# Attention probabilities transposed in row tiles of 64 queries, with paired context projections

## What was changed

The diff has four parts. The transposes are cut into row tiles of 64 queries: one half goes to bank 4, which VectorE copies, the other to bank 5, which ScalarE copies, and each copy now holds half the queries of both heads. The contraction over the 192 context features is cut into 128 + 64 in place of 96 + 96, and two K or V groups are issued as a pair whose parts of 64 rows lie in different row halves; the order of the groups changes with it. The copy out of bank 6 moves from the start of the next slot to behind the maxima of the same slot. The pieces of the normalisation for the next unit move from the last steps of a unit into its projection lump.

```diff
         qk = []
-        for c in range(L.nch):
-            qk += [("q", c, "v"), ("k", c, "a")]
-        vv = [(t, c) for t in range(TT) for c in range(0, L.NV, BANK)]
+        for c in range(0, L.nch, 2):
+            qk += [("q", c, "v"), ("q", c + 1, "v"), ("k", c, "a"), ("k", c + 1, "a")]
+        vv = [(t, c) for c in range(0, L.NV, BANK) for t in range(TT)]
...
+    def paired(self, n):
+
+        return self.L.ctx and self.groups[n][0] != "q"
+
+    def ready(self, n):
+
+        return self.n0 + (n // 2 * 2 + 2 if self.paired(n) else n + 1)
...
-    def seen(self, x):
-        return x[:, 0:len(self.tiles) * P]
+    def halves(self, bank):
+
+        return bank.rearrange("p (j i x) -> p j i x", j=2, x=64)[:, :, 0:len(self.tiles), :]
+
+    def columns(self, pT, half):
+
+        return pT.rearrange("p j (i h x) -> p j i h x", h=2, x=64)[:, :, 0:len(self.tiles), half, :]
 
 
...
                         if j == 0 and g >= 3:
-                            act.wait_ge(k.pT_ready, 2 * (g - 2))
+                            for half in range(2):
+                                act.wait_ge(k.pT_half[half], g - 2)
...
                         x = step[g - 2]
-                        act.wait_ge(k.pT_ready, 2 * (g - 2) + 2)
+                        act.wait_ge(k.pT_half[1], g - 1)
                         if g >= 4:
                             act.wait_ge(k.av_ready, g - 3)
-                        nc.scalar.activation(x.seen(k.PT[:, g % 2, 1, :]), x.seen(k.ps[:, 5, :]),
+                        nc.scalar.activation(x.columns(k.PT[:, g % 2, :, :], 1), x.halves(k.ps[:, 5, :]),
                                              ACT.Copy).then_inc(k.pT_copied_a, 1)
...
+            def group_pair(u, n):
+
+                kind, c, engine = u.groups[n]
+                L, A = u.L, u.L.at
+                out = [k.ps[:, group_bank(u, n + b), :] for b in range(2)]
+                half = [slice(64 * b, 64 * b + 64) for b in range(2)]
+                if kind == "k":
+                    w = k.w(u.layer, "wk", A)
+                    at = L.nch * P + c // 2 * P
+                    for b in range(2):
+                        nc.tensor.matmul(out[b], w[:, (c + b) * P:(c + b + 1) * P], k.cT[:, 0, :], start=True, stop=False)
+                    for b in range(2):
+                        nc.tensor.matmul(out[b], w[half[b], at:at + P], k.cT[half[b], 1, :],
+                                         start=False, stop=True).then_inc(k.prod_ready, 1)
+                else:
+                    t, c0 = c
+                    nv = min(BANK, L.NV)
+                    w = k.w(u.layer, "wv", A).rearrange("p (c n) -> p c n", c=KD)
+                    for b in range(2):
+                        nc.tensor.matmul(out[b][:, 0:nv], k.cT[:, 0, (t + b) * P:(t + b + 1) * P], w[:, 0, c0:c0 + nv],
+                                         start=True, stop=False)
+                    for b in range(2):
+                        nc.tensor.matmul(out[b][:, 0:nv], k.cT[half[b], 1, (t + b) * P:(t + b + 1) * P],
+                                         w[half[b], 1, c0:c0 + nv], start=False, stop=True).then_inc(k.prod_ready, 1)
...
-                    group(u, n)
+                    if not u.paired(n):
+                        group(u, n)
+                    elif n % 2:
+                        group_pair(u, n - 1)
...
                         a, h, c, r0, b = x.place(s, j)
-                        pe.wait_ge(k.pT_copied_a if j else k.pT_copied_v, g - 2)
+                        if j == 0:
+                            pe.wait_ge(k.pT_copied_v, g - 2)
+                            pe.wait_ge(k.pT_copied_a, g - 2)
                         for kt in range(2):
...
+                    if g >= 3:
+                        pe.wait_ge(k.pT_copied_v, g - 2)
+                        pe.wait_ge(k.pT_copied_a, g - 2)
                     for j in range(2):
-                        if g >= 3:
-                            pe.wait_ge(k.pT_copied_a if j else k.pT_copied_v, g - 2)
-                        for kt, qt in x.tiles:
-                            o = kt * S + qt * P - (P * kt if x.masked else 0)
-                            i = nc.tensor.transpose(k.ps[:, 4 + j, o:o + P],
-                                                    P_of(g - 2)[:, 2 * j + qt, kt * P:(kt + 1) * P], k.ident[:])
-                        i.then_inc(k.pT_ready, 1)
+                        for n, (kt, qt) in enumerate(x.tiles):
+                            for half in range(2):
+                                rows = slice(64 * half, 64 * half + 64)
+                                i = nc.tensor.transpose(x.halves(k.ps[:, 4 + half, :])[:, j, n, :],
+                                                        P_of(g - 2)[rows, 2 * j + qt, kt * P:(kt + 1) * P],
+                                                        k.ident[rows, rows])
+                                if (j, n) == (1, len(x.tiles) - 1):
+                                    i.then_inc(k.pT_half[half], 1)
...
+            def ahead(u, n):
+
+                if u.L.nch >= 4:
+                    return {0: (0,), 2: (1,), 4: (2,), 6: (3,)}.get(n, ())
+                return {1: (0, 1), 2: (2,), u.QK: (3,)}.get(n, ())
+
...
-                if 0 <= g - 4 < LAST:
-                    x, s = step[g - 4], g - 4 - step[g - 4].g0
-                    if x.ends(s):
-                        a, c = divmod(s // x.L.CS, x.L.NC)
-                        dve.wait_ge(k.av_ready, g - 3)
-                        nc.vector.tensor_copy(OT(x)[:, c, a * S:(a + 1) * S], k.ps[:, 6, 0:S]).then_inc(k.av_normed, 1)
...
                     setup(dve, u)
                 for n in groups:
                     if u.groups[n][2] == "v":
                         evacuate(u, n)
+                    for part in ahead(u, n):
+                        norm_part(u, part)
...
+                if 0 <= g - 3 < LAST:
+                    x, s = step[g - 3], g - 3 - step[g - 3].g0
+                    if x.ends(s):
+                        a, c = divmod(s // x.L.CS, x.L.NC)
+                        dve.wait_ge(k.av_ready, g - 2)
+                        nc.vector.tensor_copy(OT(x)[:, c, a * S:(a + 1) * S], k.ps[:, 6, 0:S]).then_inc(k.av_normed, 1)
                 if 0 <= g - 2 < LAST:
                     x = step[g - 2]
-                    dve.wait_ge(k.pT_ready, 2 * (g - 2) + 1)
+                    dve.wait_ge(k.pT_half[0], g - 1)
                     if g >= 4:
                         dve.wait_ge(k.av_ready, g - 3)
-                    nc.vector.tensor_copy(x.seen(k.PT[:, g % 2, 0, :]), x.seen(k.ps[:, 4, :])).then_inc(k.pT_copied_v, 1)
+                    nc.vector.tensor_copy(x.columns(k.PT[:, g % 2, :, :], 0), x.halves(k.ps[:, 4, :])
+                                          ).then_inc(k.pT_copied_v, 1)
                 if g in output:
...
-                if g < LAST:
-                    part = g - step[g].g1 + 8
-                    if 0 <= part < 6:
-                        norm_part(step[g], part)
+                if g < LAST and g == step[g].g0 + (step[g].L.G + 4 if step[g].L.res_h else 4):
+                    norm_part(step[g], 4)
+                    norm_part(step[g], 5)
...
+def _context(c):
+
+    c = c.reshape(NPAIR, 2 * S, DC).transpose(0, 2, 1)
+    return np.stack([c[:, 0:P], np.concatenate([c[:, P:], c[:, P:]], axis=1)], axis=2)
+
+
+def _context_keys(w):
+
+    low = w[P:].reshape(DC - P, -1, 2, P)
+    return np.concatenate([w[0:P], low.transpose(2, 0, 1, 3).reshape(P, -1)], axis=1)
+
+
+def _context_values(w):
+
+    return np.concatenate([w[0:P], np.concatenate([w[P:], w[P:]], axis=0)], axis=1)
```

More of the change, by code:

```diff
@@ L60, in __init__ @@
         nq = self.nch * P
-        for key, n in (("wq", KD * (2 * D if normed else nq)), ("wk", 0 if normed else KD * nq),
+        for key, n in (("wq", KD * (2 * D if normed else nq)),
+                       ("wk", 0 if normed else nq + nq // 2 if ctx else KD * nq),
                        ("wv", KD * self.NV), ("wo", self.NC * D),
@@ L168, in __init__ @@
         self.pT_ready = sem("pT_ready")
+        self.pT_half = [sem(f"pT_half{n}") for n in range(2)]
         self.pT_copied_v = sem("pT_copied_v")
@@ L188, in __init__ @@
         self.loop_sems = (self.ctx_in, self.stored)
-        self.loop_count = 34
+        self.loop_count = 36
         self.x_in = sem("x_in")
@@ L521, in _ @@
                         sp.wait_ge(k.prod_ready, u.n0)
-                    sp.dma_start(k.cT[0:CR, :, :], k.dram["ctxT"][u.pair]).then_inc(k.ctx_in, 16)
+                    sp.dma_start(k.cT[:], k.dram["ctxT"][u.pair]).then_inc(k.ctx_in, 16)
                 if u.pair == 0 and u.index:
@@ L558, in evacuate @@
                 src = k.ps[:, group_bank(u, n), :]
-                act.wait_ge(k.prod_ready, u.n0 + n + 1)
+                act.wait_ge(k.prod_ready, u.ready(n))
                 if kind == "k" and L.qkv_bias:
@@ L603, in group @@
                 kind, c, engine = u.groups[n]
-                L, A, kr = u.L, u.L.at, u.L.kr
```

(28 more changed lines are left out.)

## The program it belongs to

```python
q = x @ Wq                       # 8 x 256 x 256, then 16 heads of 64 (or 8 of 32, 8 of 64)
k, v = y @ Wk, y @ Wv            # y: 8 x 256 x 192
att = softmax(q_h @ k_h.T * scale, axis=-1)        # 256 queries x 256 keys for each head
x = x + concat_h(att @ v_h) @ Wo + bo
```

## Baseline

| what | before |
|---|---|
| median of three runs | 3683.01 us (3682.74 to 3683.53) |
| the profiled execution | 3683.24 us |
| its span, mean granted TensorE clock | 3681.5 us, 0.92 |
| busy PE / weight loads | 3166.7 us (86%) / 1950.5 us (53%) |
| busy DVE / ACT / POOL | 1782.1 us (48%) / 1327.5 us (36%) / 917.8 us (25%) |
| PE busy in the stretch 1104 to 1288 us | 173.3 of 184 us, granted clock 1.00 |

### One profiled run, no edit

The page is one execution under the profiler, slowest core; times in us unless marked ns, Lnnn a source line. Parts: engine busy times, 40 slices in busy tenths (PEclk is TensorE's granted clock), DMA queues, the critical chain, the costliest instruction groups (busy, mean ns, idle before and its releaser), DMA issues. The chain is left out here.

```text
span 3681.5 us, 46318 instructions
## 1 busy us (share of the span) xinstructions
PE 3166.7 (86%) x16268; PEld 1950.5 (53%) x16268; DVE 1782.1 (48%) x4590; ACT 1327.5 (36%) x4388; POOL 917.8 (25%) x775
## 2 busy tenths in 40 slices
PE   8999858878899997879999999899999998962994
PEld 4555545555455564446655555564455555541662
DVE  5666674444445454546755444336444455451002
ACT  4555423333334442326654444300333444310110
POOL 3444300000223231114433222200222233223003
PEclk9999978888999996569999999999999999976997
DMA  1000010000000000010000000220000000041112
GB/s 49 1 5 18 22 44 3 0 0 0 22 5 1 5 1 15 0 47 1 1 5 28 5 5 1 107 100 0 25 1 1 1 5 11 5 183 48 58 57 80
DMA packets 18688, 89.05 MB, mean 24 GB/s; under 512 B 2286, under 2 KB 10701, under 8 KB 15040
## 3 DMA queue, kind: packets, MB, share of 16 engines
q1 hardware_dynamic: 15424, 79.03, 5.6%
q0 software_dynamic: 3072, 7.50, 0.7%
HBM read 72.74 MB, written 14.68 MB: 24 GB/s over the span
## 5 line engine op out<-in xcount | busy, mean ns | idle before, releaser
L550 POOL TENSOR_TENSOR Pb<-Pb,rs 128x256 f32<-128x256 f32 (+1 forms) x343 | 462.6, 1359 | 1029.1 <-DVE rs L816 1028.6
L812 DVE TENSOR_REDUCE nm<-ps 128x2 f32<-128x512 f32 x768 | 516.4, 673 | 193.2 <-PE ps L675 190.4
L584 ACT ACTIVATE Pb<-ps,nm 128x256 f32<-128x256 f32 (+1 forms) x1028 | 458.7, 454 | 369.9 <-DVE nm L812 366.6
L701 PE MATMUL ps<-PT,work 128*64 128x256 f32 (+3 forms) x3072 | 388.6, 372 | 77.3 <-DVE work L801 75.1
L675 PE MATMUL ps<-work 64*128 64x256 f32 (+3 forms) x3072 | 411.3, 384 | 3.7 <-ACT Pb L584 3.7
L550 POOL TENSOR_TENSOR work<-work,rs 128x1024 f32<-128x1024 f32 (+2 forms) x169 | 228.8, 1364 | 461.4 <-DVE rs L816 461.3
L701 PEld LDWEIGHTS ps<-PT,work 128*64 128x64 f32 (+1 forms) x3072 | 177.5, 125 | 272.7 <-DVE work L801 152.8
L675 PEld LDWEIGHTS ps<-work 64*128 64x128 f32 (+1 forms) x3072 | 249.4, 185 | 136.2 <-issue 104.4
L610 PE MATMUL ps<-hT,arena 128*128 128x512 f32 x544 | 265.8, 611 | 42.8 <-ACT hT L513 36.3
L822 DVE COPY PT<-ps 128x512 f32<-128x512 f32 (+1 forms) x384 | 248.1, 646 | 96.2 <-PE ps L713 95.9
L584 ACT ACTIVATE work<-ps,nm 128x256 f32<-128x256 f32 (+1 forms) x508 | 226.9, 454 | 167.2 <-DVE nm L812 165.9
(11 more groups left out here) (291 smaller groups left out, 4263.6 us busy)
## 6 DMA issues: line engine op xcount, KB each, us to landing
work<-moe SPq DMA_DIRECT2D x10, 2048.0 KB, 26.8
arena<-moe SPq DMA_DIRECT2D x6, 2048.0 KB, 13.3
arena<-w SPq DMA_DIRECT2D x2, 4224.0 KB, 13.1
cT<-ctxT SPq DMA_DIRECT2D x16, 384.0 KB, 3.4
arena<-w SPq DMA_DIRECT2D x1, 4096.0 KB, 13.6
xb<-work SPq DMA_DIRECT2D x2, 2048.0 KB, 9.1
Pb<-xb SPq DMA_DIRECT2D x8, 512.0 KB, 4.7
arena<-w SPq DMA_DIRECT2D x2, 1282.0 KB, 5.4
```

The lines of the kernel that those rows point to most:

```text
L550: i = nc.gpsimd.tensor_tensor(x, x, inv.unsqueeze(3).to_broadcast(list(x.shape)), ALU.mult)
L584: nc.scalar.activation(P_of(g)[:, m, 0:keys], k.ps[:, 2 * (g % 2) + j, q * S:q * S + keys], ACT.Exp, bias=k.nm[:, g % 16, m:m + 1], accum_ ...
L701: i = nc.tensor.matmul(k.ps[r0:r0 + (L.VW if L.wide else L.dh), 6, q0:S], v, k.PT[:, (g - 3) % 2, j, kt * S:(kt + 1) * S - q0], start=star ...
L812: nc.vector.tensor_reduce(k.nm[:, g % 16, 2 * j:2 * j + 2], src, AX.X, ALU.max, negate=True).then_inc(k.negmax_ready, 1)
```

## Forecast, written ahead of the run

The prediction took TensorE to bound the chains where the change acts. Its terms, 60 (wait for bank 6) + 40 (transposes) + 30 (context) + 5 (normalisation), took 135 us off, giving about 3550 us, range 3460 to 3690.

## Measured

Run time went down by 4.1%.

The changed kernel takes 3533.68 us (median of four runs, 3532.70 to 3534.11), the kernel before 3683.27 us beside it. The ratio is 0.9592, with a 95% interval of 0.9575 to 0.9609: 150 us less. The profiled execution took 3533.62 us, its span 3531.9 us, the mean granted clock 0.912 (0.920 before).

The account below looks back on a forecast made before the run.

Parts of the forecast that it names:

- TensorE bounds the chains: In the chains where the change acts, time moves with TensorE's records and waits; the other engines finish in their shade.
- The wait for the copy of bank 6, 60 us off: Before the products with V, TensorE idles 75.1 us for this copy; moved behind the maxima, it saves 60 us.
- The forecast remainder: Before the products with V, a little may return as waits for the copies of PT; no size given.
- The transposes, 40 us off: If two halves cost one load, 107 ns, some 25 ns are won on each of 2,816 transposes; 40 us counted.
- The context, 30 us off: Context projections: paired halves side by side save 0.95 us a pair; 30 us counted for 44 K pairs, zero for V.
- The normalisation, 5 us off: Moving the normalisation was to give perhaps 5 us.
- The strongest way to end slower: Transposes: sixteen loads without overlap take 1.47 us, not 1.09; 134 us over 352 steps, 3817 us at worst; slower 0.22.

## Afterwards

### Why the prediction was right, and which of its terms were not

The prediction was 3550 us, and the kernel took 3533.68. The main cause is two parts of the change that need each other. With the transposes in two row halves TensorE makes two halves in 62 ns where one full tile took 109 ns, which shortens a plain unmasked step of the layers with heads of 64 from 3.12 to 2.63 us. And VectorE's new order empties the PSUM bank of the products with V (bank 6) one place earlier and takes the pieces of the normalisation out of the last steps of a unit, so that the products with V can start in that shorter step. Four measured corners show it:

| | VectorE's old order | VectorE's new order |
|---|---|---|
| full tiles | 3683 us (old context) | 3621 us (new context) |
| row tiles | 3650 us (new context), 3638 us (old) | 3534 us (new context), 3526 us (old) |

With the new context the row tiles are worth 87 us beside the new order; with the old context and the old order they are worth 45 us. The new order is worth 116 us beside the row tiles; with full tiles it brings 63 us, the new context included. So the two bring 108 us one by one and 150 us together, since both work on the same step: a shorter step leaves less time for the copy that empties the bank of the products with V, and with the row tiles in the old order TensorE waited 115 us for it.

**TensorE bounds the chains** held. Its busy time fell by 151 us, the span by 150 us, and its idle time stayed at 516 us: the 75 us of waits for bank 6 went, and about as many came before the products with V, the scores and the V projections.

**The wait for the copy of bank 6, 60 us off** was about right: with only that copy put back the kernel took 3585 us, 51 us more. The forecast remainder came too, 25 us of waits for the copies of the transposed probabilities.

**The transposes, 40 us off** was the right mechanism and too small; they measured 87 us. The step that failed was the price: a pair of halves was to cost what one load of a full transpose costs, 107 ns (0.86 us of loads over eight). It costs 62 ns. The full tile was priced too high as well: 1.09 us over eight is 136 ns, but that takes in the end of the last record, and by their starts full tiles stood 109 ns apart. At 107 ns a pair would thus have won next to nothing. The forecast took 25 ns for each, measured were 47, and the two errors partly cancelled. The trace of before showed that records in row tiles overlap: the first records of the two heads' scores began 14 ns apart, and later ones 216 ns apart in each of two lanes that ran side by side; the 142 ns that the prediction gave them was only the time divided by the count. On the page, too, the scores' 3,072 loads were busy for 249 us with a mean of 185 ns each, whose sum is 568 us: a sign of overlap. With the halves issued one after the other in place of by turns, the step of layer 6 grew from 2.71 to 3.01 us and the kernel took 3635 us (some 30 us of the loss in layer 0, where the granted clock was lower, 0.81 in the first 184 us in place of 0.93), so the gain comes from overlap and not from shorter streams alone.

On this the Trainium skill, "TensorE: Matmul & The Clock Gate", section "Why this matters for your kernels", says that matmuls in different row tiles run side by side, starting at most 4 ns apart. The trace agrees: the two halves of a transpose began within 4 ns.

**The context, 30 us off** was wrong. The records did get 51 us shorter, but with the context put back the kernel took 3526 us, so the pairs brought nothing. The prediction saw that V pairs wait for a bank and counted nothing for them; their waits (24.4 us) were more than the 16 us by which V's records got shorter, and the slot of the V lump in layer 7 took 18.34 us with pairs and 16.66 without. It missed that a lump now ends in a pair, whose copies begin only when both parts are done: the scores behind it wait another 22 us. It also took the two parts of 64 rows for one record's time, while four such records took 1.06 us where two full ones take 0.86. The K pairs, on which the 30 us rested, seem to keep a part: without the V slot a unit of layer 7 is 1.2 us shorter with the pairs. K pairs alone were not run.

**The normalisation, 5 us off** was the worst term. With all of VectorE's order put back the kernel took 3650 us, with the copy alone 3585 us: beside the old place of the copy, the pieces cost 65 us. In the old order a piece of some 1.5 us stood between two copies in the last steps of each unit, and the products with V waited behind it, 1.63 us in one slot of layer 7; all their waits for the copy came to 115 us with the pieces there and 39 us without. The prediction gave no working for the 5 us and did not ask what stands behind the pieces in VectorE's queue. What they cost behind the copy's new place was not run.

So two terms were too small and one was too large, and that the sum came within 16 us was in part luck: the terms were added as if each stood alone, while the parts need each other. Put back, the copy costs 51 us, the pieces 65 us on top of it and the tiles 87 us, 203 us in all, for a change of 150. **The strongest way to end slower**, loads of the two halves that do not overlap, did not happen: sixteen loads filled 0.57 us, not 1.47.

### What to carry to other kernels

A transpose that is cut into two row halves, issued by turns into two banks, can nearly halve TensorE's time for it (62 ns in place of 109 here); judge it from records of the same kernel that already run in row tiles, by their starts and not by means. Then look at what stands behind the shorter step: a small copy that stands behind other work of its engine can hold up the next wait, and here putting it and the normalisation back lost 116 of the 150 us. Pairing groups that go through three banks took back in waits what it saved in records; whether pairs for K alone or a fourth bank would help was not tried.

### What the hardware showed that was not expected

TensorE began records of the other row half that stood four places further down the program, ahead of three that had not begun. The scores of the second head stand four records behind those of the first, and both began within 14 ns. With the halves of the transposes one after the other, the ninth record began 7 ns behind the fifth, and the last record of the first half began after three of the second half had begun, as the spacing of the records and the starts of the two copies tell. The same page of the Trainium skill, "TensorE: Matmul & The Clock Gate", says in section "The mechanism" that matmuls start in strict program order; these two traces differ from that, and the measurement decides.

Behind the transposes, a record whose tile has another number of rows begins some 93 ns later than one whose tile has as many. Behind the last full transpose a full tile began 109 ns later, and a score in row tiles 203 ns. Behind the last pair of halves a score of 64 rows began some 60 ns later, a score of 32 rows 153 ns, and the full tile of a mask 155 ns. So a plain step with heads of 64 gained 0.49 us, where eight times 47 ns would be 0.38, since its scores now follow transposes of their own kind; and a masked step gained 0.18, where six times 47 ns would be 0.28, since its mask no longer does.

In layer 0 the granted clock fell after a pause of TensorE that the moved normalisation makes. Stretches of the changed kernel (columns: PE, PEld, DVE, ACT and POOL busy, granted clock, DMA share, GB/s):

```profile
95.00:98.00 3.00, 1.77 (x14) 1.24 (x15) 2.05 (x12) 0.35 (x2) 0.00 (x0) 0.96 0.00 0
98.00:109.00 11.00, 11.00 (x65) 6.21 (x62) 3.82 (x8) 4.43 (x18) 3.22 (x4) 0.55 0.00 0
```

A clock of 0.55 is close to the lower level of 1.2 GHz. The unit took 66.4 us, and 60.1 us with the old order, whose clock stayed at 1.00. With only the copy of bank 6 put back TensorE was busy 1.88 of the same 3 us, the clock stayed at 1.00 and the unit took 60.2 us; but its next two units took 64.8 us each, with a granted clock of 0.64 from 160 to 170 us. So the pause alone does not decide it, and what does was left open. Layer 0 lost its gain by it: its four units took 253 us before, 245 us with row tiles in the old order and 255 us after.
